# Tables of a mixing stage loaded during attention into their own room, and the choice of experts placed beside the folding of second weights

### What does this kernel compute?

```python
x = x + _L0_attn_ref(_layernorm(x), qkv_w, qkv_b, proj_w, proj_b)      # 16 heads
x = x + _L0_ffn_ref(_layernorm(x), Wp1, bp1, Wp2, bp2, W1, b1, W2, b2, Wo, bo)
x = x + _L1_attn_ref(_layernorm(x), time_decay, ..., Wk, Wv, Wr, Wo)   # a scan over the sequence, gated
x = x + _L1_ffn_ref(_layernorm(x), router_..., expert_..., w1, b1, w2, b2)  # 8 experts, top 2 per token

def _L0_ffn_ref(hidden_states, ...):
    last = hidden_states[:, -1, :]
    logits = gelu(last @ Wp1 + bp1) @ Wp2 + bp2
    sel = argmax(softmax(logits), axis=-1)        # one of 8 experts per sequence
    h = gelu(einsum('bsh,bhf->bsf', hidden_states, W1[sel]) + b1[sel][:, None, :])
    reasoned = einsum('bsf,bfh->bsh', h, W2[sel]) + b2[sel][:, None, :]
    return hidden_states + 0.3 * (reasoned @ Wo + bo)
```

### Which lines change?

The tables get room of their own: they are allocated before attention, beside its buffers, not after it in the memory that it frees. To make room, attention's `edge` rows shrink from one row for all head pairs to one that the DMA repeats. The sync engine issues two table loads at the end of each step of attention's loop, from the third group on, with a semaphore for the chooser's four and one for the others. In the second stage, the chooser's Gelu goes ahead of ScalarE's four copies of the folded second weights, its last matmul goes between the third and the fourth bank of that folding, and on VectorE the statistics and reciprocal roots of the first norm go ahead of the logits and the argmax.

```diff
+    def load(self, sp, n):
+        early = n < len(self.chooser)
+        dst, src = self.chooser[n] if early else self.loads[n - len(self.chooser)]
+        sp.dma_start(dst, src).then_inc(self.c_in if early else self.w_in, 16)
...
-        edge = sb("edge", [2, 2, PROWS], BF16)
+        edge = sb("edge", [C_ROWS, 2, GT], BF16)
...
-                    sp.dma_start(KP[at:at + C_ROWS, buf, :, :].rearrange("p j t -> p (j t)"), edge[:, 1, :]).then_inc(ones_in, 16)
+                    sp.dma_start(KP[at:at + C_ROWS, buf, :, :], edge[:, 1:2, :].to_broadcast([C_ROWS, PAIRS, GT])).then_inc(ones_in, 16)
...
                 if valid(g + 1):
                     shift_in(g + 1, 0)
+
+                for n in range(2 * (g - 2), 2 * (g - 1)):
+                    if 0 <= n < len(tables.chooser) + len(tables.loads):
+                        tables.load(sp, n)
...
             sp.dma_start(L[:, :], X[P - 1:P, TPB - 1::TPB, :]).then_inc(last_in, 16)
-            for dst, src in tables.chooser:
-                sp.dma_start(dst, src).then_inc(c_in, 16)
-            for dst, src in tables.loads:
-                sp.dma_start(dst, src).then_inc(w_in, 16)
...
+            act.wait_ge(c_full, 2)
+            nc.scalar.activation(NT_[:, :], PM[:, N_BATCH:2 * N_BATCH], ACT.Gelu, bias=tables.bp1[:, 0:1]).then_inc(c_out, 1)
             for n, bank in enumerate((*PH, PO, PVG[0])):
                 act.wait_ge(wo_full, n + 1)
...
-            act.wait_ge(c_full, 2)
-            nc.scalar.activation(NT_[:, :], PM[:, N_BATCH:2 * N_BATCH], ACT.Gelu, bias=tables.bp1[:, 0:1]).then_inc(c_out, 1)
...
+            norm_stats(0, 0)
+            rsqrts(0)
+            dve.wait_ge(c_full, 3)
+            nc.vector.tensor_tensor(logits[:, :], PM[0:N_BATCH, 2 * N_BATCH:2 * N_BATCH + EB], tables.bp2[0:N_BATCH, :], ALU.add)\
+                .then_inc(c_chain, 1)
...
+            nc.vector.max_index(index[:, :], best[:, :], logits[:, :]).then_inc(chosen, 1)
...
             for k in range(STEPS):
-                if valid(k):
+                if valid(k) and k > 0:
                     norm_stats(0, k)
...
-                if norms(k):
+                if norms(k) and k > 0:
                     rsqrts(k)
...
             for n, bank in enumerate((*PH, PO, PVG[0])):
+                if n == 3:
+                    pe.wait_ge(c_out, 2)
+                    nc.tensor.matmul(PM[0:N_BATCH, 2 * N_BATCH:2 * N_BATCH + EB], NT_[:, :], tables.Wp2[:, :], start=True, stop=True)\
+                        .then_inc(c_full, 1)
                 pe.wait_ge(t_out, n + 1)
...
+        tables = Tables(chip, ctx, t)
         chip.phase = "attn_"
-        attention(nc, chip, X, ident, t["L0_attn_x"], t["L0_attn_qkv_w"], t["L0_attn_qkv_b"],
+        attention(nc, chip, X, ident, tables, t["L0_attn_x"], t["L0_attn_qkv_w"], t["L0_attn_qkv_b"],
```

More of the change, by code:

```diff
@@ L144, in __init__ @@
             (self.L0[:, :, 0:F], t["L0_ffn_W1"].rearrange("e k f -> k e f"))]
-        self.w_in = chip.sem(ctx, "tables_in")
+        self.w_in, self.c_in = chip.sem(ctx, "tables_in"), chip.sem(ctx, "chooser_in")
+    def load(self, sp, n):
+        early = n < len(self.chooser)
+        dst, src = self.chooser[n] if early else self.loads[n - len(self.chooser)]
+        sp.dma_start(dst, src).then_inc(self.c_in if early else self.w_in, 16)
 class Ring:
@@ L223, with attention @@
 NEWTON_OPS = 4 * NEWTON
-def attention(nc, chip, X, ident, x_in, qkv_w, qkv_b, proj_w, proj_b):
+def attention(nc, chip, X, ident, tables, x_in, qkv_w, qkv_b, proj_w, proj_b):
     qscale = float(HD) ** -0.5
@@ L232, in attention @@
     SHARED = 3
-    PROWS = PAIRS * GT
     OCT = 8
@@ L349, in pack @@
                         at = HALF * i + SHIFT_ROW
-                        sp.dma_start(QP[at:at + C_ROWS, buf, :, :].rearrange("p j t -> p (j t)"), edge[:, 0, :])\
+                        sp.dma_start(QP[at:at + C_ROWS, buf, :, :], edge[:, 0:1, :].to_broadcast([C_ROWS, PAIRS, GT]))\
                             .then_inc(packed[buf], 16)
@@ L964, in sem @@
             return chip.sem(ctx, "b_" + name)
-        c_in, last_in, c_chain, c_newton, c_full, c_out, chosen = (
-            sem(n) for n in "c_in last_in c_chain c_newton c_full c_out chosen".split())
+        c_in = tables.c_in
+        last_in, c_chain, c_newton, c_full, c_out, chosen = (
+            sem(n) for n in "last_in c_chain c_newton c_full c_out chosen".split())
         sel_in, consts, zero_set, act_set, dve_set, pe_set, mix_set, t_full, t_out, wo_full, wo_out, b2_set, b2_out = (
@@ L1367, in _ @@
                 nc.vector.tensor_scalar(WM[:, m, 1, :], WT[:, 0, :], scale, None, ALU.mult).then_inc(mix_set, 1)
[L1368 to L1376, removed]
             def norm_stats(n, g):
@@ L1621, in fold @@
                                             ALU.add).then_inc(bias_out, 1)
+            norm_stats(0, 0)
[3 more added lines that the diff above has]
+                .then_inc(c_chain, 1)
+            dve.wait_ge(c_chain, 5)
+            nc.vector.max(best[:, :], logits[:, :]).then_inc(c_chain, 1)
+            dve.wait_ge(c_chain, 6)
+            nc.vector.max_index(index[:, :], best[:, :], logits[:, :]).then_inc(chosen, 1)
+            dve.wait_ge(mix_set, 16)
+            dve.wait_ge(act_set, 3)
             for k in range(STEPS):
-                if valid(k):
+                if valid(k) and k > 0:
                     norm_stats(0, k)
@@ L1743, in _ @@
                 mm.then_inc(wo_full, 1)
-            pe.wait_ge(c_out, 2)
-            nc.tensor.matmul(PM[0:N_BATCH, 2 * N_BATCH:2 * N_BATCH + EB], NT_[:, :], tables.Wp2[:, :], start=True, stop=True)\
-                .then_inc(c_full, 1)
             pe.wait_ge(mix_set, 16)
@@ L1975, in _ @@
                 pool.wait_ge(id_set, 1)
+        tables = Tables(chip, ctx, t)
         chip.phase = "attn_"
-        attention(nc, chip, X, ident, t["L0_attn_x"], t["L0_attn_qkv_w"], t["L0_attn_qkv_b"],
+        attention(nc, chip, X, ident, tables, t["L0_attn_x"], t["L0_attn_qkv_w"], t["L0_attn_qkv_b"],
                   t["L0_attn_proj_w"], t["L0_attn_proj_b"])
         routed = Routed(chip, ctx, E, H)
-        tables = Tables(chip, ctx, t)
         ring = Ring(chip, ctx, tables, routed)
```

### Where does the old version spend its time?

One profiled execution on the slowest core, in us unless ns is written; L12 is line 12 of the kernel. 1 busy time (PEld: TensorE's weight loads), 2 busy tenths in 40 slices (PEclk: granted clock), 3 DMA queues, 4 the chain that ended last, 5 costly groups with the idle time before them and its releaser, 6 DMA issues.

```text
span 1082.3 us, 24777 instructions
## 1 busy us (share of the span) xinstructions
PE 940.1 (87%) x7911; PEld 667.1 (62%) x7911; DVE 726.9 (67%) x2128; ACT 656.5 (61%) x1433; POOL 518.1 (48%) x808
## 2 busy tenths in 40 slices
PE   2799999999999999827999999984789699999992
PEld 0244444444544454326877777773679599999992
DVE  6788889889899989114278888988643133343444
ACT  2178888888888888713378877783434244444440
POOL 5666566666655550000002555554577255555552
PEclk9789999999999999966599989997799899999997
DMA  7322222222222220063012222211345444466865
GB/s 199 89 61 62 63 62 63 64 68 76 73 64 78 68 71 3 2 189 120 20 42 75 72 68 86 67 60 43 129 134 164 140 150 149 164 202 207 279 205 190
DMA packets 90795, 111.50 MB, mean 103 GB/s; under 512 B 13524, under 2 KB 67914, under 8 KB 90608
## 3 DMA queue, kind: packets, MB, share of 16 engines
q1 hardware_dynamic: 81600, 92.61, 28.2%
q0 software_dynamic: 8640, 16.93, 4.8%
q10 hardware_dynamic: 432, 0.39, 0.2%
HBM read 29.65 MB, written 23.09 MB: 49 GB/s over the span
## 4 chain that ended last, share of the span: by engine, by line
PE 33%; DVE 16%; issue 3%; DMA 2%; SPq 2%; ACT 1%; POOL 0%; DVEq 0%; POOLq 0%; ACTq 0%
PE mix_bpt L1920 11%; PE mix_bph L1910 6%; PE mix_bpvg L1910 5%; DVE mix_stat L1380 2%; PE mix_bpt L1902 1%; DVE mix_ST L1435 1%; PE mix_bpo L1777 1%; PE mix_bpm L1847 1%; PE mix_bpvg L1796 1%; PE mix_bph L1764 1%; PE mix_bpo L1779 1%; PE mix_bpvg L1797 1%; DVE X L1452 1%; DVE mix_MM L1448 1%; SPq L1028 1%
## 5 line engine op out<-in xcount | busy, mean ns | idle before, releaser
L590 DVE TENSOR_REDUCE attn_NM<-attn_smax 128x2 f32<-128x512 f32 x512 | 325.6, 683 | 43.9 <-PE attn_smax L720 41.6
L515 ACT ACTIVATE attn_PR<-attn_score 128x512 f32<-128x512 f32 x512 | 278.1, 598 | 58.8 <-PE attn_score L736 56.5
L1165 POOL DMA_INDIRECT sorted_rows<-mix_ZX,mix_SI x128 | 127.0, 992 | 205.5 <-issue 154.1
L1173 POOL DMA_INDIRECT results<-mix_YS,mix_IT x142 | 141.3, 995 | 128.4 <-DVE mix_IT L1668 84.9
L720 PE MATMUL attn_smax<-attn_KP,attn_QP 64*128 64x256 bf16 x1024 | 170.8, 279 | 15.1 <-DMA attn_KP<-attn_edge 12.5
L736 PE MATMUL attn_score<-attn_QP,attn_KP 64*128 64x256 bf16 x1024 | 165.3, 273 | 11.5 <-DVE attn_NM L590 8.8
L1303 ACT ACTIVATE mix_W<-mix_bph,attn_L 128x256 f32<-128x256 f32 x142 | 60.4, 474 | 160.7 <-PE mix_bph L1910 160.7
L736 PEld LDWEIGHTS attn_score<-attn_QP,attn_KP 64*128 64x128 bf16 x1024 | 70.8, 94 | 114.4 <-ACT attn_PR L515 82.4
L1920 PEld LDWEIGHTS mix_bpt<-attn_W2T,mix_W 128*128 128x128 f32 x1136 | 137.7, 192 | 5.2 <-issue 1.7
L1920 PE MATMUL mix_bpt<-attn_W2T,mix_W 128*128 x1136 | 138.6, 275 | 1.3 <-DVE mix_YB L1675 0.7
L768 PE MATMUL attn_pv<-attn_PR,attn_V 128*32 128x256 f32 x2048 | 136.8, 385 | 2.6 <-ACT attn_PVS L523 2.0
(11 more groups left out here) (316 smaller groups left out, 1611.2 us busy)
## 6 DMA issues: line engine op xcount, KB each, us to landing
attn_L<-attn_WX SPq DMA_DIRECT2D x71, 322.0 KB, 2.8
attn_QP<-attn_S SPq DMA_DIRECT2D x96, 128.0 KB
attn_KP<-attn_S SPq DMA_DIRECT2D x93, 128.0 KB
attn_W2raw<-sorted_rows SPq DMA_DIRECT2D x71, 130.0 KB, 2.2
mix_W<-attn_L SPq DMA_DIRECT2D x32, 257.0 KB
attn_w_raw<-results SPq DMA_DIRECT2D x14, 512.0 KB, 4.8
attn_w_raw<-in_L_ffn_w SPq DMA_DIRECT2D x16, 256.0 KB, 6.3
out<-X SPq DMA_DIRECT2D x7, 512.0 KB, 4.2
```

What stands on the lines that cost most here:

```text
L515: nc.scalar.activation(PR[:, n % PRB, :], SC[n % SCB][:, :], ACT.Exp).then_inc(exp_out, 1)
L590: nc.vector.tensor_reduce(NM[:, k % NMB, :, h ^ 1], PM[n % SCB][:, :].rearrange("p (t m) -> p t m", t=TPB), AX.X, ALU.max, negate=True).th ...
L1165: nc.gpsimd.indirect_dma_start(out=sorted_rows, out_offset=bass.IndirectOffsetOnAxis(ap=SI[:, g % ZBUFS, n, i:i + 1], axis=0), in_=ZX[:, g ...
L1173: nc.gpsimd.indirect_dma_start(out=results, out_offset=bass.IndirectOffsetOnAxis(ap=IT[:, j % OUTS, n:n + 1], axis=0), in_=YS[:, j % OUTS, ...
```

### How fast was the old version?

| | us |
|---|---|
| median of 3 runs | 1084.76 |
| lowest, highest | 1082.04, 1085.47 |
| profiled execution, its own time | 1084.04 |
| profiled execution, span | 1082.3 |
| PE busy (share of the span) | 940.1 (87%) |
| VectorE busy | 726.9 (67%) |
| ScalarE busy | 656.5 (61%) |
| GpSimd busy | 518.1 (48%) |

### What happened to the run time?

Faster: a run takes 2.3% less time than it did.

| | before, us | after, us |
|---|---|---|
| median of 4 runs on one chip | 1084.92 | 1058.88 |
| lowest, highest | 1082.04, 1085.47 | 1057.82, 1059.93 |
| profiled execution, its own time | 1084.04 | 1058.46 |
| profiled execution, span | 1082.3 | 1056.7 |

The ratio is 0.9765, with a 95% interval of 0.9745 to 0.9785: 26.0 us less. Executions of one kernel spread by several us here (the kernel before took 1080.03 to 1086.70 in sixteen), so single traces are compared by what lies between two marks, and kernels by ratios.

What follows compares the result with a forecast made beforehand. The prediction took the mixing stage's chain to hang on its start, held by late table loads. Wait 17 us plus order 5 us gave 22, with 1 us for the clock and up to 1 us attention cost: 1062 us, range 1047 to 1070.

Steps and rivals of the forecast that it cites:

- the wait at the start of the second stage: Mixing stage's start: tables loaded during attention remove TensorE's 18.09 us idle wait, about 17 us off.
- the order: Behind the stage's start: first norm moved ahead of the logits, 3.9 us filling 5.80 us of VectorE idle time; 5 us.
- logits and choice: In the mixing stage's prologue: logits, choice and folding of the experts' weights come some 5 us earlier still.
- The activation's part: In the mixing stage's prologue: the activation goes ahead of ScalarE's four copies; no size of its own given.
- The loads beside attention: During attention: 2.4 MB of table loads on mostly idle DMA may cost attention up to 1 us.
- the lead reaches the end: From mixing stage to kernel's end: its chain hangs on the start, so nearly all of 22 us should reach the end.
- The slower end: Loads delay attention's just-in-time transfers, low clock lasts far longer into mixing; all 22 us and more lost, 1089 us; slower: 0.03.
- come as much earlier: Mixing stage's start: expert weights queue behind less and come earlier by as much as the stage, about 17 us.
- the clock: TensorE from the expert folding on: full clock for part of some 40 us, up to 15 us more, 1 us counted.
- The reason given: TensorE at the mixing stage's start: without the long idle time the clock may stay up for part of the work.

### Why the prediction held, and where its steps missed

The main cause of the 26.0 us (1084.92 to 1058.88) is the wait at the start of the second stage. TensorE stood idle for 18.09 us there until the last of the tables landed, and 1.06 us with the tables loaded during attention. With this part of the change alone the kernel took 1064.28 us beside 1082.68, 18.4 us less; its trace shows 16.8 us at the stage's start and the same 16.8 us at the expert products that follow (each group's matmuls with the first weights of its chosen experts). The prediction had 17 us for it.

The second cause is the order. With the order alone the kernel's median was 1076.04 us beside 1082.68, 6.6 us less, but two of its eight executions took 1089.57 and 1090.24 us, and one more, run later, 1089.14 us. The prediction had 5 us, by a norm of 3.9 us moved into 5.80 us of idle time; in the trace of the changed kernel the first folding of the routed experts' weights comes 4.7 us closer to the stage's start (15.87 us, 20.58 before), in the two traces of the order alone 3.2 us. Part of this step missed: logits and choice were to come some 5 us earlier as well, and come 2.4 us closer to the stage's start (the logits 12.92 us after it, 15.33 before). They now stand behind the norm, which ends at 476.47 us, while the matmul that they need is done at 475.50. The activation's part is seen as well: its table load, 1.28 us, stood behind ScalarE's four copies at 493.53 us, on the way to the logits; now it runs at 468.41 us, and the activation's input comes only at 471.4 us. (The Trainium skill, page "ScalarE: Activation LUTs", section "What ACT_TABLE_LOAD costs", gives about 1283 ns for such a load; the trace agrees, with 1.28 us.) The moves of the norm and of the activation were not run apart, so how the 4.7 us divide between them is open.

The loads beside attention were reckoned at up to 1 us. They cost nothing that shows: attention's end, by the sync engine's first transfer after it, is at 462.86 to 463.44 us in the three traces with them and at 463.03 to 465.79 us in the five without.

That the lead reaches the end was right too: it is 27.1 us at the third expert product and 25.6 us at the routed experts' last matmul. The slower end, in which the loads hold up attention and the low clock lasts far longer, did not come in the eight executions of the changed kernel (1057.01 to 1062.15 us). Its second half did come with the order alone: 43.4 us from the first to the third expert product (36.9 before) in the two traced executions of 1089 us. That the prediction had named 1089 us too is chance: it meant the whole change.

Another step missed: that the experts' weights "come as much earlier" as the stage's start. Their first load is issued at 466.10 us, 10.1 us earlier than before (476.21) and not 17: what stood ahead of it was not TensorE's wait for the tables but the sync engine's issuing of them, from 463.66 to 474.51 us. So the issue of these weights, which ends at 478.83 us, now stands in front of the choice: written at 477.0 us, it is sent at 479.25 us, lands 4.84 us later (1.8 us before), and the first product waits 1.62 us for the rows of the chosen experts. (The Trainium skill, page "DMA: Bandwidth & Descriptors", section "Anatomy of one DMA — SWDGE (gpsimd) path", puts the fixed part of a transfer on GpSimd's queue at about 2.0 us; the transfer of the choice before, on the sync engine's queue, took 1.8 us, close to it.) The 3.0 us more go with the weight loads in front: the DMA engines are full from 478 to 480 us in the changed kernel (a busy share of 1.09 in the windows view) and nearly idle from 494 to 498 us before (0.03), and the early tables with the old order show 4.8 us as well. With the tables early and the old order, the chosen weights left at 485.22 us against 485.06, though the choice was 2.2 us later: this part of the new order buys nothing. It did not change the sum: the first product still gained 21.5 us, as the three foldings ahead of it are 1.1 us closer together in this trace and the wait for the rows costs 0.9 us of that.

The term that was mis-sized is the clock, counted as 1 us. In the first trace of the changed kernel the granted clock returns at 494 us and not at 537, and 6.2 us are gained between the first and the second expert product, after the schedule's 21.5. The reason given, that without the idle stretch the clock stays up, is not what happened: it fell to 0.57 at 470 to 474 us, to 0.50 at 482 to 494 us and again at 505 to 511 us, but came back sooner. With the early tables alone there was no long idle stretch either, and the first to the third product took 36.9 us as before. And with TensorE kept busy through the wait of the kernel before, the time was the same (1081.96 us beside 1082.73), although the clock was up through most of the wait. What sets it in a given execution stays open: the traced executions show 28.6 to 43.4 us for the stretch from the first to the third product. The changed kernel, measured again beside the other kernels, was 23.3 us faster (1059.42 us beside 1082.73), so of its gain some 21.5 us are the schedule's by the trace. The 1.8 to 4.5 us beyond that go with the clock in its traces; that the change itself earns these was not shown.

### What carries over to other kernels?

Loads whose data depend on nothing belong in a stage that leaves the DMA engines mostly idle (a busy share of 0.2 to 0.3 in most slices of attention here), if room can be found for their targets; what they save is read from the idle time in front of the next stage's first instruction. Look then at the queue that issues them: clearing the tables out of it left sixteen weight loads just ahead of a transfer of 0.1 KB that ends a wait. And a part of the chain that another one covers, here the earlier choice, gains nothing until that other one is moved as well.

### What did the runs show of the hardware?

TensorE may be busy and stay at half clock: before, 32.97 of 35 us between 500 and 535 us at a granted 0.50, and with the order alone 47.96 of 50 us at 0.54. One and the same kernel, that with the new order alone, took 1074.07 to 1077.18 us in six executions and 1089.14 to 1090.24 us in three, and the two of the three that were traced show the long half-clock stretch. An earlier start of attention bought nothing: with the smaller edge rows (two fills of 0.30 us on GpSimd, 1.79 us before) TensorE's second early projection begins at 16.45 us (18.02 before), but the wait behind it, which the transfer of these rows ends, grew from 12.48 to 14.03 us, and the first scores start at 32.55 us (32.57 before).
